# Gate coefficients by three masked products, and a query projection spread over the steps, in a fused convolution, memory, attention and scan kernel

## The chip, the cores and the metric

The kernel runs on one core of a Trainium2 chip. The metric is the device time of one execution in microseconds, and the number compared is the median of several runs. The engines are called by short names: PE is TensorE's products and PEld its weight loads, DVE is VectorE, ACT is ScalarE, POOL is GpSimd, SP is SyncE. Each has its own queue and works through it in order; they wait for each other on semaphores.

## The reference, cut to what matters

Four layers are applied one after the other to x, each with a residual. The change lies in the second one, a memory that is trained by gradient steps while it reads the input:

```python
q = _l2norm(jnp.einsum('btcd,de->btce', x, Wq))
...
def step(carry, x_t):
    params, mom = carry
    k = _l2norm(x_t @ Wk)
    v = x_t @ Wv
    lr = MAX_LR * jnp.mean(jax.nn.sigmoid(x_t @ w_lr), axis=1)
    forget = jnp.mean(jax.nn.sigmoid(x_t @ w_forget), axis=1)
    eta = jnp.mean(jax.nn.sigmoid(x_t @ w_eta), axis=1)
    g = grad_fn(params, k, v)
    ...   # new_mom = eta * m - lr * g ; new_p = p * (1 - forget) + new_mom
(paramsT, momT), _ = jax.lax.scan(step, (params0, mom0), jnp.swapaxes(x, 0, 1))
final = jax.tree.map(lambda p: jnp.mean(p, axis=0), paramsT)
return _mlp(final, q)
```

There are 16 steps. The memory is two blocks of 64 x 128 and 128 x 64 weights, one copy for each of 8 images. The keys k, the values v and the three gates are needed from step 0 on; the queries q only after the last step.

## The kernel before, in words

Everything is written in engine order by hand: one block for each engine, and the order of the lines in it is the order of its queue. The layers follow each other: the convolution, a group norm, the memory with its 16 steps t = 0 to 15, attention, and the scans. PSUM has eight banks of 512 columns, and the kernel gives each a fixed use at each time.

Ahead of the steps PE multiplies the normed input `xn` by `wk` (L1040), by the gate weights (L1045, six rows of output) and by `wv` (L1040 again). ACT squares the keys into `sq`, PE sums the squares with `square_sums` (L1051: eight products of 128 x 2 columns), ACT and DVE make the reciprocal norm, PE turns it (`turn_all`, L1057), and DVE multiplies it into the keys (`keys`, L717, the buffer `kbd`, of which `k_all` is the whole). The first step's keys are ready first, and then the first product of step 0 goes (`first_sum`, L1092).

A step is one chain of small products on PE: first layer up (L1092, or L1232 from the step before), down (`by_image`, L1116, products of 16 columns), second layer up (`by_halves`, L1107, 32 columns), down (L1116), then the backward chain (L1107, L1116), the turning of operands by the identity (`turn`, L1121), and the gradients of four weights (`gradient`, L1131). ACT takes results out of PSUM and makes GELU, square and tanh (L474, L475, L479, L489); DVE makes the arguments and slopes and updates the weights (L740, L747, L758, L763); POOL multiplies the old weights by what is kept of them (L330, L338) and makes slope factors (L344 to L356). `fill` and `keep_warm` are idle products: a matrix of zeros in bf16 times 512 columns, whose result nobody reads.

Step 0 has more in it, since neither the momentum nor old gradients exist yet. PE spreads the gate values to the partitions (`memory_coefficients`, L1075 to L1083: ten products out of `vals`), and DVE copies them out of PSUM (`coefficients`, L728 to L733: `eta_e`, `keep_e`, `eta_d`, `keep_d`, and the learning rate `lrn`). Then PE makes the query projection (`project(2, par("wq"), xn)`, L1040), ACT squares it (L497) and copies it to `qraw` (L502), PE sums the squares (L1051), DVE clamps them into `q_inv` (L810) and POOL raises them to the power -0.5 (L375). DVE spreads `q_inv` over columns in step 1 (L818, into `hf`), and after step 15 PE turns it and DVE multiplies it into `qraw`.

Of the kernel before, what the change touches and what calls it, by code (L numbers as in the profile page):

```python
# [35 lines left out]
POOL_SET = {"zero": 1, "inv512": 2, "xpad": 3, "bd": 5, "kv": 7, "scan": 11}  # L36
# [11 lines left out]
def _const_layout():  # L48
    at = 0
    for name, width in (("ident", P), ("pair_half", P), ("sum16", P), ("ones64", P), ("dup64", P),  # L50
                        ("same_pair", P), ("center", C), ("center_t", P), ("half_sel", 2 * P), ("tok_sel", J * P), ("gate_scale", 2),
                        ("eps", 1), ("head_sum", 2 * 32)):
        CONST_COLS[name] = (at, at + width)
        at += width
    return at
# [23 lines left out]
def conv_attn_scan_kernel(nc, xs_d, band_d, const_d, param_d, out_d):  # L79
    ctx = ExitStack()  # L80
    with ctx:
# [82 lines left out]
        vals = sb("vals", [6, J * NS])  # L164
        eta_e = sb("eta_e", [P, NS * 8])
# [134 lines left out]
        def _(pool):  # L300
# [24 lines left out]
            pool.memset(minus_half[:, :], -0.5).then_inc(sem("half_set"), 1)  # L325
            for t in range(NS):
# [98 lines left out]
        def _(act):  # L425
# [41 lines left out]
            act.wait_ge(sem("kbd_first"), 1)  # L467
            act.wait_ge(sem("h_cleared"), 1)
            act.activation(ps[:, 5, 0:P], k_all[:, 0:P], ACT.Copy).then_inc(sem("k_seed"), 1)
            for t in range(NS):  # L470
# [19 lines left out]

                hidden(0, "z0_done", "u0_ready", "z0_sq")
                evicted(h1bd[:, :], 5, 0, "h1_ps", "h1_ready")
                if t:
                    turned(6, 0, "w20_tp", "w20_d", -0.5)
                else:
                    act.wait_ge(sem("kq_done"), 2)
                    act.activation(sq[:, :, :], ps[:, 2:4, :], ACT.Square).then_inc(sem("kq_sq"), 1)  # L497
# [3 lines left out]
                else:  # L501
                    act.activation(qraw[:, :], psf[:, 2 * BANK:4 * BANK], ACT.Copy).then_inc(sem("qraw"), 1)  # L502
                evicted(rbd[:, :], 5, 0, "h2_ps", "r_ready")
                tanh(1, th1, "y1", "tanh1")
                if t:
                    turned(6, 1, "w11_tp", "w11_e")
                tanh(0, z_t0[:, 0, :], "y0", "tanh0")
# [92 lines left out]
        def _(dve):  # L600
# [63 lines left out]
            def group_norm(n):  # L664
# [29 lines left out]
                for j in range(J):  # L694
# [7 lines left out]
            dve.tensor_scalar(vals[:, :], gsum[:, :], cst("gate_scale", 6)[:, 0:1], cst("gate_scale", 6)[:, 1:2], ALU.mult, ALU.add)\  # L702
               .then_inc(sem("vals"), 1)
# [5 lines left out]
                            k_inv[:, :].unsqueeze(2).broadcast_to([P, 2 * J * BH, C])).then_inc(sem("k_spread"), 1)  # L709

# [3 lines left out]
            def keys(first, end):  # L714
                for b2 in range(BH):
                    s = slice(64 * b2, 64 * b2 + 64)
                    last = dve.tensor_tensor(kbd[:, :].rearrange("p (t j g w) -> p g t j w", t=NS, j=J, g=BH)[s, b2, first:end],  # L717
                                             kraw[s, :].rearrange("p (j t w) -> p t j w", j=J, t=NS)[:, first:end],
                                             psf[s, 2 * BANK:4 * BANK].rearrange("p (j t w) -> p t j w", j=J, t=NS)[:, first:end], ALU.mult)
                return last  # L720

            keys(0, 1).then_inc(sem("kbd_first"), 1)
            keys(1, NS).then_inc(sem("kbd_ready"), 1)

            def coefficients():
                dve.wait_ge(sem("coef_ps"), 1)
                for i, buf in ((0, eta_e), (1, keep_e)):
                    dve.tensor_copy(buf[:, :].rearrange("p (t j g) -> p g j t", t=NS, j=J),  # L728
                                    ps[:, 1, 128 * i:128 * i + 128].rearrange("p (g j t) -> p g j t", g=BH, j=J))
                for i, buf in ((0, eta_d), (1, keep_d)):  # L730
                    dve.tensor_copy(buf[:, :].rearrange("p (t j) -> p j t", t=NS),
                                    ps[:, 1, 256 + 64 * i:320 + 64 * i].rearrange("p (j t) -> p j t", j=J))
                dve.tensor_copy(lrn[:, :], ps[:, 1, 384:384 + NS]).then_inc(sem("coef_ready"), 1)  # L733
# [15 lines left out]
            for t in range(NS):  # L749
# [26 lines left out]
                if t:  # L776
# [18 lines left out]
                dve.scalar_tensor_tensor(z_p[:, 1, :], th1, -1.0, z_g[:, 1, :], ALU.add, ALU.mult).then_inc(sem("slope1"), 1)  # L795

# [11 lines left out]
                else:  # L808
                    dve.wait_ge(sem("kq_sum"), 2)
                    dve.tensor_scalar(q_inv[:, :], ps[:, 0, 2 * J * BH:4 * J * BH], 1e-24, None, ALU.max).then_inc(sem("q_squares"), 1)  # L810
# [5 lines left out]
                if t == 1:  # L816
                    dve.wait_ge(sem("q_inv"), 1)
# [8 lines left out]
            dve.wait_ge(sem("qraw"), 1)  # L826
# [148 lines left out]
        def _(pe):  # L975
# [45 lines left out]
            keep_warm(0, 8)  # L1021
# [7 lines left out]
            keep_warm(0, 6)  # L1029
# [18 lines left out]
            def square_sums(bank, col):  # L1048

                for i in range(2 * J):  # L1050
                    mm = pe.matmul(ps[:, bank, col + BH * i:col + BH * i + BH], sq[:, i // J, (i % J) * P:(i % J + 1) * P],  # L1051
                                   cst("ones64")[:, 0:P:64], start=True, stop=True)
# [16 lines left out]
            fill(0, 0, BANK, 2)  # L1069

            def memory_coefficients(part):

                if part == 0:
                    for j in range(J):
                        pe.matmul(ps[:, 1, 384:384 + NS], cst("tok_sel", 6)[:, j * P:(j + 1) * P], vals[:, j * NS:(j + 1) * NS],  # L1075
                                  start=(j == 0), stop=(j == J - 1))
                else:
                    i, gate = part - 1, 3 - part
                    for b2 in range(BH):
                        r = 3 * b2 + gate  # L1080
# [424 lines left out]
```

## Time and profile before

| what | us |
|---|---|
| three timed runs | 341.7, 343.35, 343.85 |
| their median | 343.35 |
| the profiled execution's own time | 343.77 |
| its span, first to last instruction | 341.9 |
| mean granted TensorE clock over the span | 0.904 of 2.4 GHz |

The span is what the trace's time axis covers; the 1.9 us between the span and the execution's own time lie outside it. The three runs differ by 2.15 us. The granted clock of TensorE has two levels, 1.00 (2.4 GHz) and 0.50 (1.2 GHz); a row that gives a number between them covers some time at either.

### The profile page before, as it was taken

The page shows a single profiled execution, that of the slowest core. Times are in us where ns is not written, and L with a number is a line of the kernel's source. Part 1 is how long each engine was busy: PE and PEld are TensorE (multiplying, and loading weights), DVE is VectorE, ACT ScalarE, POOL GpSimd, SP SyncE. Part 2 cuts the span into 40 slices and gives each one's busy share as a digit, 9 for nine tenths or more (in the row PEclk, how much of TensorE's full clock was granted, in tenths as well). Part 3 has the DMA queues.
Part 4 walks back from the last instruction along what each step waited for, and adds up shares of the span by engine and source line. Part 5 has one row for each costly group of instructions (what it writes and reads, how often), then busy time and mean ns, then how long its engine had stood idle before and what let it go on. Part 6 is the DMA issues. An engine that isn't in the chain of part 4 may idle for free.

```text
span 341.9 us, 7875 instructions
## 1 busy us (share of the span) xinstructions
PE 291.3 (85%) x3219; PEld 195.5 (57%) x3241; DVE 230.6 (67%) x432; ACT 147.5 (43%) x335; POOL 165.2 (48%) x232
## 2 busy tenths in 40 slices
PE   8699699799999999999999999979857768786563
PEld 3243357577777787777777777743335634224122
DVE  0914635124587778887787777765696998599964
ACT  2002481414355656555555565424126521985002
POOL 9800001555367788777777777600000662487501
PEclk9989996655699999999999999999999889969569
DMA  8100000000000000000000000000000000000001
GB/s 307 74 0 0 2 0 1 2 2 1 2 3 2 4 3 2 2 2 3 4 4 2 4 2 2 3 0 0 2 2 0 0 2 0 1 0 0 0 1 63
DMA packets 900, 4.29 MB, mean 13 GB/s; under 512 B 96, under 2 KB 96, under 8 KB 864
## 3 DMA queue, kind: packets, MB, share of 16 engines
q1 hardware_dynamic: 864, 3.78, 2.9%
q8 instruction: 26, 0.43, 0.5%
q14 instruction: 10, 0.08, 0.1%
HBM read 3.26 MB, written 0.52 MB: 11 GB/s over the span
## 4 chain that ended last, share of the span: by engine, by line
PE 64%; DVE 27%; issue 4%; ACT 4%; POOL 0%; DVEq 0%; ACTq 0%; POOLq 0%
PE ps L1121 15%; PE ps L1116 9%; PE ps L1131 7%; PE ps L1107 6%; PE ps L1005 4%; PE ps L1040 3%; PE ps L1092 3%; DVE arena_mem L740 3%; DVE rb L951 2%; PE ps L1057 2%; PE ps L1213 2%; DVE arena_att L866 2%; DVE arena_att L937 2%; PE ps L1265 1%; PE ps L1051 1%
## 5 line engine op out<-in xcount | busy, mean ns | idle before, releaser
L344 POOL TENSOR_SCALAR z_e<-z_sq 128x128 f32<-128x128 f32 x32 | 9.5, 298 | 75.1 <-ACT z_sq L475 74.0
L980 PE MATMUL ps<-zero 128*128 128x512 bf16 x128 | 34.8, 423 | 4.7 <-DVE uf L886 2.7
L740 DVE TENSOR_TENSOR arena_mem<-ps,arena_mem 128x512 f32<-128x512 f32 x48 | 31.5, 685 | 8.7 <-PE ps L1131 8.7
L484 ACT ACTIVATE arena_mem<-ps 128x512 f32<-128x512 f32 x45 | 26.9, 598 | 16.7 <-PE ps L1121 14.9
L330 POOL TENSOR_TENSOR arena_mem<-arena_mem,keep_e 128x512 f32<-128x512 f32 x32 | 33.4, 1042 | 0.0
L338 POOL TENSOR_TENSOR arena_mem<-arena_mem,keep_d 128x512 f32<-128x512 f32 x32 | 33.3, 1040 | 0.0
L1121 PE MATMUL ps<-const_sb,arena_mem 128*128 128x128 f32 x180 | 30.9, 296 | 0.0
L980 PEld LDWEIGHTS ps<-zero 128*128 128x128 bf16 x134 | 13.5, 108 | 25.3 <-issue 10.7
L1116 PE MATMUL ps<-act_u,arena_mem 128*64 128x16 f32 x512 | 21.4, 215 | 5.3 <-DVE arena_mem L740 3.3
L1116 PEld LDWEIGHTS ps<-act_u,arena_mem 128*64 128x64 f32 x512 | 18.7, 142 | 11.6 <-issue 11.6
L1131 PE MATMUL ps<-arena_mem 32*128 32x128 f32 x512 | 24.7, 312 | 0.0
L1121 PEld LDWEIGHTS ps<-const_sb,arena_mem 128*128 128x128 f32 x180 | 19.8, 146 | 2.8 <-issue 0.2
L1131 PEld LDWEIGHTS ps<-arena_mem 32*128 32x128 f32 x512 | 18.5, 200 | 4.2 <-issue 3.3
L758 DVE TENSOR_TENSOR ps<-ps,eta_d 128x512 f32<-128x512 f32 x30 | 20.7, 692 | 0.0
L758 DVE TENSOR_TENSOR ps<-ps,eta_e 128x512 f32<-128x512 f32 x30 | 20.7, 690 | 0.0
L388 POOL TENSOR_TENSOR arena_att<-arena_att 128x1024 f32<-128x1024 f32 x2 | 5.5, 2771 | 28.7 <-DVE arena_att L886 28.6
L747 DVE TENSOR_TENSOR arena_mem<-ps,arena_mem 128x512 f32<-128x512 f32 x16 | 11.1, 692 | 11.4 <-PE ps L1131 11.4
L474 ACT ACTIVATE act_u<-ps 128x128 f32<-128x128 f32 x32 | 8.9, 277 | 21.5 <-PE ps L1232 20.6
L347 POOL TENSOR_TENSOR z_f<-z_e,act_u 128x128 f32<-128x128 f32 x32 | 14.6, 457 | 4.8 <-POOL z_e L344 0.2
L814 DVE SCALAR_TENSOR_TENSOR arena_mem<-arena_mem,ps 128x128 f32<-128x128 f32 x16 | 4.6, 288 | 17.5 <-PE ps L1213 17.5
L1005 PE MATMUL ps<-arena_conv 128*128 128x512 f32 x24 | 12.2, 673 | 3.2 <-DVE arena_conv L633 3.2
L510 ACT ACTIVATE arena_mem<-ps,lrn 128x512 f32<-128x512 f32 x16 | 11.0, 687 | 8.2 <-PE ps L1121 8.2
(270 smaller groups left out, 685.6 us busy)
## 6 DMA issues: line engine op xcount, KB each, us to landing
param_sb<-param SPq DMA_DIRECT2D x1, 1001.5 KB, 8.7
const_sb<-const SPq DMA_DIRECT2D x1, 897.5 KB, 5.3
arena_conv<-band SPq DMA_DIRECT2D x1, 768.0 KB, 6.7
xs_sb<-xs SPq DMA_DIRECT2D x1, 512.0 KB, 3.5
out<-xh SPq DMA_DIRECT2D x2, 256.0 KB, 2.1
```

The lines of the kernel that those rows point to most:

```text
L330: pool.tensor_tensor(qe[:, m, :].rearrange("p (b d) -> p b d", b=8), we[:, m, :].rearrange("p (b d) -> p b d", b=8), keep_e[:, t * 8:(t + ...
L338: pool.tensor_tensor(by_pair(kept), by_pair(w), keep_d[:, t * J:(t + 1) * J].unsqueeze(2).broadcast_to([P, J, E1]), ALU.mult).then_inc(sem ...
L347: pool.tensor_tensor(z_f[:, i, :], z_e[:, i, :], act_u[:, i, :], ALU.mult).then_inc(sem("pool_link"), 1)
L484: act.activation(we[:, 1, :] if m == 1 else wd[:, m, :], ps[:, bank, :], ACT.Copy, scale=scale).then_inc(sem(cp), 1)
L740: dve.tensor_tensor(by_pair(w11 if m == 1 else we[:, m, :]), momentum(m), by_pair(qe[:, m, :]), ALU.add)\
L758: dve.tensor_tensor(v, v, eta, ALU.mult).then_inc(sem(f"scaled{m}"), 1)
L980: pe.matmul(ps[:, bank, :], zero_bf[:, 0:P], zero_bf[:, :], start=True, stop=True)
L1005: mm = pe.matmul(ps[:, m, :], bandv[:, q, d, m, :], xpad[:, q, :, d:d + C], start=(q == 0 and d == 0), stop=(q == 1 and d == 2))
L1107: mm = pe.matmul(ps[64 * h:64 * h + 64, bank, col + 32 * j:col + 32 * j + 32], w[:, P * j + 64 * h:P * j + 64 * h + 64], x[:, 32 * j:32 * ...
L1116: mm = pe.matmul(ps[64 * g:64 * g + 64, bank, col + n:col + n + W], w[:, P * j + 64 * g:P * j + 64 * g + 64], x[:, n:n + W], start=False, ...
L1121: return pe.transpose(ps[:, bank, col:col + P], x, ident)
L1131: mm = pe.matmul(ps[:, j, P * m:P * m + P], left[32 * j:32 * j + 32, :], right[32 * j:32 * j + 32, :], start=clear, stop=False, skip_group ...
```

## The change

The gate values are multiplied on DVE by a mask of 6 x 7 columns into `gate_vals`, and three products with constant left sides (`one_rows`, `half_rows`, `tok_rows`) then spread them, in place of ten products; they go to bank 6 in place of bank 1. The learning rate comes out as four columns for each step, of which DVE keeps a partition's own one by a mask and a sum (`lr_pairs`, `own_pair`). The query projection is cut in two halves `query(0)` and `query(1)`, the first ahead of step 0's first product and the second behind it, in banks 0 and 1. ACT squares and copies each half by itself, in two places of step 0. The sums of squares go one by one into steps 1 to 8, the clamp into step 9, the power in four parts into steps 10 to 13, the spreading over columns into step 14. The second half of the keys of the later steps is made after step 0's first argument. Idle products move: four before `turn_all` become one, two behind it go, seven new ones stand in step 0's gaps, one more between the key sums, and five more in the group norm ahead.

```diff
@@ ACT
+                def query(n):
+                    act.wait_ge(sem("kq_done"), n + 2)
+                    act.activation(sq[:, n, :], ps[:, n, :], ACT.Square).then_inc(sem("kq_sq"), 1)
+                    act.activation(qraw[:, n * BANK:(n + 1) * BANK], ps[:, n, :], ACT.Copy).then_inc(sem("qraw"), 1)
...
@@ DVE
+            dve.tensor_tensor(gate_vals[:, :, :], vals[:, :].unsqueeze(1).broadcast_to([6, 7, J * NS]),
+                              cst("gate_rows", 6).unsqueeze(2).broadcast_to([6, 7, J * NS]), ALU.mult).then_inc(sem("vals"), 1)
...
-                dve.tensor_copy(lrn[:, :], ps[:, 1, 384:384 + NS]).then_inc(sem("coef_ready"), 1)
+                link(dve.tensor_tensor(lr_pairs[:, :, :], ps[:, 6, 384:384 + J * NS].rearrange("p (j t) -> p j t", j=J),
+                                       cst("own_pair").unsqueeze(2).broadcast_to([P, J, NS]), ALU.mult))
+                dve.tensor_reduce(lrn[:, :], lr_pairs[:, :, :].rearrange("p j t -> p t j"), AX_X, ALU.add).then_inc(sem("coef_ready"), 1)
...
+                if t == 9:
+                    dve.wait_ge(sem("kq_sum"), 1 + 2 * J)
+                    dve.tensor_scalar(q_inv[:, :], ps[:, 5, 2 * P:2 * P + 2 * J * BH], 1e-24, None, ALU.max).then_inc(sem("q_squares"), 1)
...
-                if t == 1:
-                    dve.wait_ge(sem("q_inv"), 1)
+                if t == 14:
+                    dve.wait_ge(sem("q_inv"), 4)
@@ POOL
-                if t == 0:
-                    pool.wait_ge(sem("half_set"), 1)
+                if 10 <= t < 14:
+                    part = slice(4 * (t - 10), 4 * (t - 9))
...
-                    pool.tensor_tensor(q_inv[:, :], q_inv[:, :], minus_half[:, :], ALU.pow).then_inc(sem("q_inv"), 1)
+                    pool.tensor_tensor(q_inv[:, part], q_inv[:, part], minus_half[:, part], ALU.pow).then_inc(sem("q_inv"), 1)
@@ PE
-            keep_warm(0, 8)
+            keep_warm(0, 10)
...
-            keep_warm(0, 6)
+            keep_warm(0, 9)
...
-            square_sums(4, 0).then_inc(sem("kq_sum"), 1)
+            square_sums(4, 0, range(J))
+            fill(5, 0, BANK)
+            square_sums(4, 0, range(J, 2 * J)).then_inc(sem("kq_sum"), 1)
             project(6, par("wv"), xn).then_inc(sem("v_done"), 1)
...
-            fill(5, 0, BANK, 4)
+            fill(5, 0, BANK)
...
+            def query(n):
+                pe.matmul(ps[:, n, :], par("wq"), xn[:, n * BANK:(n + 1) * BANK], start=True, stop=True).then_inc(sem("kq_done"), 1)
...
+                for at, lhs, part in ((0, "one_rows", slice(0, 4)), (256, "half_rows", slice(4, 6)), (384, "tok_rows", slice(6, 7))):
+                    n = (part.stop - part.start) * J * NS
+                    mm = pe.matmul(ps[:, 6, at:at + n], cst(lhs, 6), gate_vals[:, part, :].rearrange("p a n -> p (a n)"), start=True, stop=True)
+                mm.then_inc(sem("coef_ps"), 1)
...
+                if 1 <= t <= 2 * J:
+                    if t == 1:
+                        pe.wait_ge(sem("kq_sq"), 3)
+                    square_sums(5, 2 * P, (t - 1,), False).then_inc(sem("kq_sum"), 1)
```

PE's queue at the start of step 0, before: behind the turned norms (L1057) stand two idle products, the first product (L1092), an idle one, and the gate products (L1075, L1081, L1083).

```order
L1057 MATMUL ps<-const_sb,nrm 128x128 x7
L1068 MATMUL ps<-zero 128x128
L985 MATMUL ps<-zero 128x512 x2
L1092 MATMUL ps<-kbd,arena_mem 64x32 [waits w10_new,kbd_first]
L1092 MATMUL ps<-kbd,arena_mem 64x32 x7
L985 MATMUL ps<-zero 128x512
L1075 MATMUL ps<-vals,const_sb 128x16 [waits vals]
L1075 MATMUL ps<-vals,const_sb 128x16 x3
L1116 MATMUL ps<-act_u,arena_mem 64x16 [waits u0_ready,w20_new,k_seed]
L1116 MATMUL ps<-act_u,arena_mem 64x16 x7
L1081 MATMUL ps<-vals,const_sb 128x64 x2
L1083 MATMUL ps<-vals,const_sb 128x64
```

The same place of PE's queue in the changed kernel, where the lines of `first_sum`, `by_image` and `by_halves` are L1101, L1125 and L1116, and L1085 is a half of the query projection.

```order
L1069 MATMUL ps<-const_sb,nrm 128x128 x7
L1082 MATMUL ps<-zero 128x128
L1085 MATMUL ps<-xn,param_sb 128x512 [waits gate_sig]
L1101 MATMUL ps<-kbd,arena_mem 64x32 [waits w10_new,kbd_ready]
L1101 MATMUL ps<-kbd,arena_mem 64x32 x7
L1085 MATMUL ps<-xn,param_sb 128x512
L1125 MATMUL ps<-act_u,arena_mem 64x16 [waits u0_ready,w20_new,k_seed]
L1125 MATMUL ps<-act_u,arena_mem 64x16 x7
L1094 MATMUL ps<-gate_vals,const_sb 128x256 [waits v_ready,vals]
L1094 MATMUL ps<-gate_vals,const_sb 128x128
L1094 MATMUL ps<-gate_vals,const_sb 128x64
L997 MATMUL ps<-zero 128x512 x2
```

The two halves of the projection took the places of the idle products, the gate products moved behind the first `by_image` altogether, and two idle products stand behind them.

PE's queue in the middle of step 0, before: the projection by `wq` and later the sums of its squares (L1051) stand between the products of the step.

```order
L1169 MATMUL ps<-kbd 128x128 [waits kbd_ready,w21_new]
L1040 MATMUL ps<-xn,param_sb 128x512 x2
L1116 MATMUL ps<-act_u,arena_mem 64x16 [waits u1_ready,v_added]
L1116 MATMUL ps<-act_u,arena_mem 64x16 x7
L1107 MATMUL ps<-rbd,arena_mem 64x32 [waits y1,r_ready,gram_lr,w_turned]
L1107 MATMUL ps<-rbd,arena_mem 64x32 x7
L1121 MATMUL ps<-const_sb,act_u 128x128
L1121 MATMUL ps<-const_sb,h1bd 128x128
L1121 MATMUL ps<-const_sb,rbd 128x128
L1121 MATMUL ps<-const_sb,kbd 128x128
L1051 MATMUL ps<-const_sb,sq 128x2 [waits kq_sq]
L1051 MATMUL ps<-const_sb,sq 128x2 x7
```

The same place in the changed kernel:

```order
L997 MATMUL ps<-zero 128x512 [waits w21_new]
L1179 MATMUL ps<-kbd 128x128 [waits kbd_ready]
L997 MATMUL ps<-zero 128x512
L1125 MATMUL ps<-act_u,arena_mem 64x16 [waits u1_ready,v_added]
L1125 MATMUL ps<-act_u,arena_mem 64x16 x7
L997 MATMUL ps<-zero 128x512 x3
L1116 MATMUL ps<-rbd,arena_mem 64x32 [waits y1,r_ready,gram_lr,w_turned]
L1116 MATMUL ps<-rbd,arena_mem 64x32 x7
L1130 MATMUL ps<-const_sb,act_u 128x128
L1130 MATMUL ps<-const_sb,h1bd 128x128
L1130 MATMUL ps<-const_sb,rbd 128x128
L1130 MATMUL ps<-const_sb,kbd 128x128
```

Projection and sums are gone from here, and five idle products stand between the step's own ones.

## Rows read from the trace of the kernel before

**Rows 1.** The page, 40 slices of the span: PE's busy tenths and the granted clock.

```profile
PE   8699699799999999999999999979857768786563
PEclk9989996655699999999999999999999889969569
```

**Rows 2.** Stretches: length, busy (x instructions) of PE, PEld, DVE, ACT, POOL; clock, DMA, GB/s.

```profile
53.00:54.00 1.00, 1.00 (x21) 0.97 (x20) 0.97 (x2) 0.00 (x0) 0.76 (x3) 1.00 0.00 0
54.00:55.00 1.00, 1.00 (x9) 0.97 (x8) 0.48 (x2) 0.28 (x1) 0.09 (x1) 0.62 0.00 0
61.00:62.00 1.00, 0.52 (x1) 0.00 (x0) 0.00 (x0) 0.45 (x1) 0.00 (x0) 0.97 0.00 0
64.00:65.00 1.00, 0.85 (x17) 0.82 (x18) 0.29 (x1) 0.39 (x3) 1.00 (x2) 0.74 0.00 0
87.00:88.00 1.00, 1.00 (x17) 0.93 (x16) 0.00 (x0) 0.41 (x1) 0.00 (x0) 0.50 0.00 0
91.00:92.00 1.00, 0.71 (x6) 0.44 (x7) 1.00 (x4) 0.45 (x2) 0.23 (x1) 0.61 0.00 0
110.00:200.00 90.00, 87.65 (x1561) 70.63 (x1570) 71.18 (x159) 53.51 (x158) 67.47 (x119) 1.00 0.01 3
```

**Rows 3.** Timeline, PE: step 0's first product, and the product that ends each step.

```profile
51.56 0.66 PE L1092 MATMUL ps<-kbd,arena_mem 128*64 128x32 f32 x16 [0.38 <-DVE kbd L717]
...
74.56 0.80 PE L1232 MATMUL ps<-a_lr,arena_mem 128*128 128x128 f32 x2
...
90.40 0.80 PE L1232 MATMUL ps<-a_lr,arena_mem 128*128 128x128 f32 x2
...
100.20 0.49 PE L1232 MATMUL ps<-a_lr,arena_mem 128*128 128x128 f32 x2
...
109.43 0.49 PE L1232 MATMUL ps<-a_lr,arena_mem 128*128 128x128 f32 x2
```

**Rows 4.** Chain of waits ahead of step 0 and in it: start, us, what.

```profile
45.26 1.88 PE ps L1051 x16
47.14 1.82 PE ps L1040 x4
48.96 0.86 PE ps L985 x4
...
52.48 1.06 PE ps L1075 x8
...
58.42 3.11 PE ps L1040 x4
61.55 1.02 ACT sq L497
...
66.03 3.21 PE ps L1051 x16
```

**Rows 5.** Chain of waits in steps 2 and 3.

```profile
98.18 0.59 PE ps L1092 x16
...
101.14 0.65 PE ps L1116 x16
...
105.14 0.59 PE ps L1107 x16
```

**Rows 6.** Timeline: DVE's spread of the key norms ahead of step 0.

```profile
48.33 0.69 DVE L708 COPY nrm<-k_inv 128x1024 f32<-128x1024 f32 x1
```

**Rows 7.** Timeline: the power and the spreading of the query norms, and the waits of POOL and DVE in a later step.

```profile
69.59 2.93 POOL L375 TENSOR_TENSOR q_inv<-q_inv,minus_half 128x16 f32<-128x16 f32 x1 [0.43 <-DVE q_inv L810]
89.22 0.69 DVE L818 COPY hf<-q_inv 128x1024 f32<-128x1024 f32 x1
100.33 1.29 DVE L740 TENSOR_TENSOR arena_mem<-ps,arena_mem 128x512 f32<-128x512 f32 x2 [0.52 <-PE ps L1131]
101.25 0.30 POOL L344 TENSOR_SCALAR z_e<-z_sq 128x128 f32<-128x128 f32 x1 [1.51 <-ACT z_sq L475]
```

More of the change, by code:

```diff
@@ L34 @@
 UP_BANKS = ((0, 1, 3, 7), (0, 1, 2, 3))
-POOL_SET = {"zero": 1, "inv512": 2, "xpad": 3, "bd": 5, "kv": 7, "scan": 11}
+POOL_SET = {"zero": 1, "inv512": 2, "xpad": 3, "bd": 5, "kv": 7, "half": 8, "scan": 12}
 ROWS_HIDDEN = (0, 2)
@@ L501, in _ @@
                 else:
-                    act.activation(qraw[:, :], psf[:, 2 * BANK:4 * BANK], ACT.Copy).then_inc(sem("qraw"), 1)
+                    query(0)
                 evicted(rbd[:, :], 5, 0, "h2_ps", "r_ready")
@@ L506, in _ @@
                     turned(6, 1, "w11_tp", "w11_e")
+                else:
+                    query(1)
                 tanh(0, z_t0[:, 0, :], "y0", "tanh0")
@@ L713, in _, with keys @@
             dve.wait_ge(sem("inv_tp"), 1)
[L714 to L723, printed above, removed]
+            def keys(b2, first, end):
+                s = slice(64 * b2, 64 * b2 + 64)
+                return dve.tensor_tensor(kbd[:, :].rearrange("p (t j g w) -> p g t j w", t=NS, j=J, g=BH)[s, b2, first:end],
+                                         kraw[s, :].rearrange("p (j t w) -> p t j w", j=J, t=NS)[:, first:end],
+                                         psf[s, 2 * BANK:4 * BANK].rearrange("p (j t w) -> p t j w", j=J, t=NS)[:, first:end], ALU.mult)
+            for b2 in range(BH):
+                keys(b2, 0, 1).then_inc(sem("kbd_ready"), 1)
+            keys(0, 1, NS).then_inc(sem("kbd_ready"), 1)
             def coefficients():
@@ L824, in _ @@
             updated(2, "w21_new", "g21", NS)
-            dve.wait_ge(sem("qraw"), 1)
+            dve.wait_ge(sem("qraw"), 2)
             dve.wait_ge(sem("inv_tp"), 2)
@@ L1046, in _, with square_sums @@
             mm.then_inc(sem("gate_done"), 1)
-            def square_sums(bank, col):
-                for i in range(2 * J):
+            def square_sums(bank, col, rows, clear=True):
+                for i in rows:
                     mm = pe.matmul(ps[:, bank, col + BH * i:col + BH * i + BH], sq[:, i // J, (i % J) * P:(i % J + 1) * P],
-                                   cst("ones64")[:, 0:P:64], start=True, stop=True)
+                                   cst("ones64")[:, 0:P:64], start=clear, stop=True, skip_group_check=not clear)
                 return mm
@@ L1136, in _ @@
                 if t == 0:
-                    fill(0, 0, BANK)
-                    pe.wait_ge(sem("vals"), 1)
-                    memory_coefficients(0)
+                    query(1)
                 elif t < NS - 1:
@@ L1221, in _ @@
                 else:
[L1222 to L1224 removed]
+                    pe.wait_ge(sem("qraw"), 2)
                 gradient(1, h1_lr, tok_raw[:, 1, :], t == 0).then_inc(sem("g11"), 1)
@@ L1412, in _constants @@
     put("center_t", center.T)
-    half = np.zeros((6, 2, BH, 64), np.float32)
-    tok = np.zeros((6, J, J, BH, W), np.float32)
+    half = np.zeros((6, BH, 64), np.float32)
+    tok = np.zeros((6, J, BH, W), np.float32)
+    rows = np.zeros((6, 7), np.float32)
     for b2 in range(BH):
-        half[3 * b2 + 2, 0, b2] = 1
-        half[3 * b2 + 1, 1, b2] = 1
-        for j in range(J):
-            tok[3 * b2, j, j, b2] = 1
-    put("half_sel", half.reshape(6, -1))
-    put("tok_sel", tok.reshape(6, -1))
+        half[3 * b2:3 * b2 + 3, b2] = 1
+        tok[3 * b2, :, b2] = 1
+        for n, gate in enumerate((2, 1)):
+            rows[3 * b2 + gate, 2 * n + b2] = 1
+            rows[3 * b2 + gate, 4 + n] = 1
+        rows[3 * b2, 6] = 1
+    put("half_rows", half.reshape(6, -1))
+    put("tok_rows", tok.reshape(6, -1))
+    put("one_rows", np.ones((6, P)))
+    put("gate_rows", rows)
+    put("own_pair", i[:, None] // 32 == np.arange(J)[None])
     one = [(-MAX_LR / W * GRAD_SCALE / 2, -MAX_LR * GRAD_SCALE / 2), (-0.5 / W, 0.5), (0.5 / W, 0.5)]
```

66 lines of the change are left out of this document (26 added, 40 removed).

## The prediction

> **What bounds the kernel now.** I read the granted clock of the page first. It dips in two places: slices 6 to 10, which are the start of the memory's steps, and the last third [rows 1]. The change touches only the first. Then I read short stretches there, to find the edges. The clock falls to 1.2 GHz early in 54 to 55 us, comes back at 61, falls again in the middle of 64 to 65 and comes back late in 91 to 92; from there the steps run at 1.00 (110 to 200 us stands for them) [rows 2]. So some 6 us and some 27 us are run at half the clock, and they cover nearly all of step 0, all of step 1 and the start of step 2. PE is not idle ahead of the first fall: it is busy 1.00 of the microsecond before it, but with products of 16 to 64 columns. Ahead of the rise at 61 it ran the query projection, 512 columns wide, for 3.11 us; ahead of the fall at 64.5 it waited for ACT (the square of the queries, 1.02 us, and what stands behind it) [rows 2, 4].
>
> Third, the timeline between the products that end each step. Step 0 goes from 51.56 to 74.56, which is 23.00 us; step 1 takes 15.84, step 2 takes 9.80 and step 3 takes 9.23 us [rows 3]. Steps 1 and 3 have the same products, so 15.84 against 9.23 is the price of the clock: 6.61 us a step, a factor of 1.72. The chain of waits runs on PE in steps 2 and 3 nearly throughout, so what is added to PE there counts in full. In step 0 the chain has work that a later step lacks: gate products, the projection (3.11), the square on ACT (1.02), the sums of squares (3.21) [rows 4].
>
> **The change part by part.** *Ahead of step 0.* `turn_all` waits behind four idle products of 0.86 us together, which the chain holds until 49.82, although DVE's spread ends at 48.33 + 0.69 = 49.02 [rows 4, 6]. Three of the four go (0.65), and one is added between the key sums (0.22): 0.4 us earlier. The linked gate values may cost DVE 0.1 of it. Bounds 0 and -0.5; I take **-0.4**. The five more idle products of the group norm stand where PE waits for DVE and end before it is done, so nothing; if they don't, 0.2 each.
>
> *Step 0, at full clock.* I add PE's pieces in the new order. `first_sum` is 0.59 [rows 5]. `query(1)` is two records of the four that take 1.82, so 0.91 [rows 4]. `by_image` is 0.65 [rows 5]. The gate products are 448 columns in all instead of ten products: by columns from 0.91 for 512 they take 0.80; by records, six at the 1.06 / 8 of the narrow ones, also 0.80 [rows 4]. Two idle products are 0.43. `by_halves` is 0.59 [rows 5]. Idle, gram, idle: 0.22 + a quarter of 0.91 + 0.22 = 0.66. `by_image` 0.65. Three idle products 0.65. That is 5.93 us. From `by_halves` on `rbd` the step is that of a later step, from 105.14 to 109.43, 4.29 us [rows 3, 5]. Sum 10.2. Two joints may add to it. ACT now squares and copies the first half ahead of `rbd`, two halves of the 1.02 us row or 1.0 us in all; it starts when the second hidden layer is ready, and PE spends `by_image` and three idle products on it meanwhile (1.3), so at most some 0.2 is left. The second half stands ahead of the tanh that POOL's first slope waits for, so the turning of that slope comes perhaps 0.2 late. I take 10.5, with 9.9 (idle products that overlap) and 12.0 (both halves of ACT's work, 2.0 us, not covered by 0.5 of PE's) as ends. Against 23.00 that is **-12.5**.
>
> *Step 1 and step 2.* At full clock step 1 takes 9.23 instead of 15.84, **-6.6**, and step 2 9.23 instead of 9.80, **-0.6**.
>
> *What is moved into the steps.* Each of steps 1 to 8 gets one sum of squares: two of the sixteen records that take 1.88 us, 0.235 us, on PE, in the chain [rows 4]. Eight are **+1.9**; if their weight loads hide behind the turning products ahead of them, +0.9. The clamp in step 9 is small and stands where DVE waits for PE. The power is cut to four parts of a quarter of 2.93, 0.73 us, and POOL waits 1.51 us for ACT at each step's end, so nothing; if a part costs as much as the whole, 4 x (2.93 - 1.51) = 5.7 us of lateness on POOL, of which the kept weights would pass on a part, say 2 [rows 7]. DVE's spread of 0.69 stands in step 14 between the last slope and the weight update, where DVE waits 0.52 at full clock: **+0.2**, at most 0.7 [rows 7]. After step 15 nothing new is late.
>
> Sum: -0.4 - 12.5 - 6.6 - 0.6 + 1.9 + 0.2 = -18.0 us. Against the profiled execution's 343.77 (span 341.9) that gives **325.8 us**. That execution lies 0.4 above the median of the three runs, which differ by 2.15 among themselves, so I move nothing for it. The rest of the kernel keeps its length, but its dips of the clock late in the span [rows 1] may fall otherwise after an earlier start: 1.5 us either way.
>
> **The rule that speaks against it.** From 110 to 200 us the clock stayed at 1.00 through steps in which 20 of some 100 products (counted in the code) are turnings [rows 2]. The Trainium skill, page "TensorE: Matmul & The Clock Gate", section "Part 4: PE-mode transpose", says that a product in transpose mode doesn't count as busy for the clock gate. By that the second half of step 0, with eight turnings among small products, would fall to 1.2 GHz in spite of idle products ahead of it, which is the first rival below; the trace speaks against it, since later steps have the same second half and keep the clock.
>
> **The rivals.** *The clock falls in step 0 all the same.* For it: the fall at 54 came with PE fully busy, so filling gaps alone need not hold it [rows 2]. Against it: the new step 0 has 512-column products (a half of the projection, two, one, one and three idle ones) where the old one had only narrow ones. Price: from the second `by_halves` on, 0.59 + 0.66 + 0.65 + 0.65 + 4.29 = 6.8 us at a factor of 1.72, +4.9; step 1 at half clock, +6.6 (and 0.2 for its sum); step 2 +0.6. Result 325.8 + 12.3 = **338 us**, still faster.
>
> *It falls and stays down longer* (the other side). The rise at 91.8 came after 27 us at half clock with PE busy 1.00 (87 to 88 stands for it) [rows 2], so a busy engine is not sure to bring it back. Steps 1 to 8 now hold a sum of squares of 2 columns, which only thins them. Each further step at half clock costs 6.6: one more gives 344.7, no change; two more give **351 us**, slower. It decides from the second step on.
>
> *The change doesn't do what it says, ACT becomes the bound of step 0.* If the squares and copies of both halves, 2.0 us, lie on the path, and POOL's powers cost 2, the time is 329.8. The copies' places behind the hidden layer and behind tanh speak against it.
>
> **How the numbers follow.** The clock holds: 0.80, of which the ACT case takes 0.08. It falls as before: 0.15. It stays down longer: 0.05. The likeliest gives 325.8. Its own bounds: below, -0.6 for step 0, -1.0 for the sums, -1.5 for the late dips, not all together, 322.5; above, +1.5 for step 0, +2 for POOL, +1.5 for the dips, 331. I take 322 to 331.5, which leaves out the two clock cases. Differences under 1% (3.4 us) can't be told from no change here. Faster by over 1% is under 339.9: 0.80 and most of 0.15, so 0.93; within 1% 0.03; slower 0.04.
>
> **What would show it.** Right: a granted clock of 1.00 from the key projection to the end of the steps; step 0 near 10.5 us and step 1 near 9.5 from `first_sum` and from one L1244 to the next; steps 1 to 8 some 0.2 longer than steps 9 to 13; POOL's four powers near 0.7 us each. Wrong: any stretch at 0.50 between 45 and 75 us, or ACT's `qraw` copies as what `by_halves` waits for.

## The result, and the profile after

The changed kernel takes **324.85 us** (median of four executions, 323.63 to 327.0), the kernel before on the same chip 342.74 (341.7 to 343.85): ratio **0.948, 95% interval 0.942 to 0.955**. 325.8 had been forecast, with 322.0 to 331.5 around it. Every ratio here is taken over the executions within 1.5% of the fastest of their kernel. The profiled execution is the longest of the four, 327.0 us with a span of 325.2 and a mean granted clock of 0.941, so what is read from its last third is on the high side.

The page of the changed kernel, 40 slices, answers to [rows 1]: PE's busy tenths and the granted clock.

```profile
PE   8699799999999999999999998898667599693582
...
PEclk9979999999999999999999999999999969787559
```

The dip of slices 6 to 10 is gone; the dips of the last third are still there. Stretches of the changed kernel, columns as in [rows 2]:

```profile
45.00:54.00 9.00, 9.00 (x71) 5.80 (x71) 6.30 (x12) 6.96 (x11) 1.07 (x3) 1.00 0.00 1
54.00:55.00 1.00, 1.00 (x9) 0.51 (x7) 0.65 (x4) 0.00 (x0) 0.00 (x0) 1.00 0.00 0
62.00:65.00 3.00, 2.98 (x53) 2.35 (x49) 2.54 (x6) 1.47 (x5) 2.32 (x5) 1.00 0.00 0
110.00:190.00 80.00, 79.53 (x1395) 63.29 (x1395) 62.51 (x141) 46.95 (x139) 63.61 (x110) 1.00 0.01 3
```

The clock is 1.00 in all of them, and PE has no gap where it had one. From 51.20 to 62.04, all of step 0, it is busy 10.84 us of 10.84. The timeline of PE, as [rows 3]: step 0's first product, and those that end steps 0, 1, 2 and 3.

```profile
51.20 0.66 PE L1101 MATMUL ps<-kbd,arena_mem 128*64 128x32 f32 x16
...
62.04 0.49 PE L1244 MATMUL ps<-a_lr,arena_mem 128*128 128x128 f32 x2
...
71.38 0.49 PE L1244 MATMUL ps<-a_lr,arena_mem 128*128 128x128 f32 x2
...
81.01 0.49 PE L1244 MATMUL ps<-a_lr,arena_mem 128*128 128x128 f32 x2
...
90.36 0.49 PE L1244 MATMUL ps<-a_lr,arena_mem 128*128 128x128 f32 x2
```

Step 0 takes 10.84 us in place of 23.00, step 1 9.34 in place of 15.84, step 2 9.63 in place of 9.80, step 3 9.35 in place of 9.23. The chain of waits of the changed kernel (start, us, what), in step 0, its end, and steps 1 and 2; it answers to [rows 4, 5]:

```profile
51.27 0.59 PE ps L1101 x16
51.85 1.05 PE ps L1085 x2
52.91 0.57 PE ps L1125 x16
53.48 1.01 PE ps L1094 x6
54.50 0.54 PE ps L997 x2
55.04 0.59 PE ps L1116 x16
...
56.96 0.75 PE ps L997 x3
57.71 0.59 PE ps L1116 x16
...
62.11 0.42 PE ps L1244 x2
...
65.82 0.12 PE ps L1063 x2
...
77.70 0.02 POOLq L358
77.72 0.43 issue
78.15 0.47 POOL z_p L359
```

Step 0 is a chain of PE's own products: the projection's second half (L1085), the gate products (L1094), idle products (L997). ScalarE's square is no longer in it. The sum of squares in step 1 (L1063) costs 0.12. Two waits are new: in step 2 POOL's queue stands for 0.43 us ahead of the slope product, and in step 10 DVE's does. The chain there:

```profile
151.90 0.02 DVEq L813
151.92 0.40 issue
```

POOL's timeline, as [rows 7]: two of the four parts of the power, and the wait of the next step's first slope work.

```profile
155.04 1.03 POOL L379 TENSOR_TENSOR q_inv<-q_inv,minus_half 128x4 f32<-128x4 f32 x1
...
156.94 0.30 POOL L347 TENSOR_SCALAR z_e<-z_sq 128x128 f32<-128x128 f32 x1 [0.87 <-ACT z_sq L479]
...
164.62 1.02 POOL L379 TENSOR_TENSOR q_inv<-q_inv,minus_half 128x4 f32<-128x4 f32 x1
...
166.17 0.30 POOL L347 TENSOR_SCALAR z_e<-z_sq 128x128 f32<-128x128 f32 x1 [0.53 <-ACT z_sq L479]
```

A quarter of the power takes 1.02 us, a third of the whole's 2.93, and POOL still waits 0.5 to 0.9 us for ACT behind it: it is hidden.

The whole account, profiled execution against profiled execution, each difference read from the products that end a step:

| stretch | before, us | after, us | difference | forecast |
|---|---|---|---|---|
| ahead of step 0 | 51.56 | 51.20 | -0.36 | -0.4 |
| step 0 | 23.00 | 10.84 | -12.16 | -12.5 |
| step 1, with one sum of squares | 15.84 | 9.34 | -6.50 | -6.6 + 0.235 |
| step 2, with one sum | 9.80 | 9.63 | -0.17 | -0.6 + 0.235 |
| steps 3 to 8, six sums | 6 x 9.23 | 6 x 9.345 | +0.69 | 6 x 0.235 |
| steps 9 to 14 | 55.36 | 55.71 | +0.35 | +0.2 |
| behind the last step product | 130.96 | 132.41 | +1.45 | 0, 1.5 either way |

That is -16.7, and 343.77 - 327.0 is 16.77. Behind the steps the clock stood at 1.2 GHz for 28.2 us before and for 35.2 after.

### The profile page after: what moved, and what is told of

Its sections match the earlier page's. It is cut to its first block, busy times and chain, and to the rows that moved or that the text cites. A ratio compares the mean times of both kernels' runs of the same rounds, so it can differ in the third digit from the quotient of the medians.

```text
span 325.2 us, 7887 instructions
## 1 busy us (share of the span) xinstructions
PE 283.1 (87%) x3234; PEld 184.2 (57%) x3234; DVE 230.7 (71%) x434; ACT 147.7 (45%) x337; POOL 166.8 (51%) x235
## 4 chain that ended last, share of the span: by engine, by line
PE 67%; DVE 25%; issue 4%; ACT 3%; POOL 0%; DVEq 0%; POOLq 0%; ACTq 0%
PE ps L1130 14%; PE ps L1125 9%; PE ps L1140 6%; PE ps L1116 6%; PE ps L992 4%; PE ps L1017 4%; PE ps L1101 3%; DVE rb L963 3%; PE ps L1052 2%; PE ps L1244 2%; DVE arena_att L878 2%; DVE arena_att L949 2%; PE ps L1227 2%; PE ps L997 2%; PE ps L1277 2%
## 5 line engine op out<-in xcount | busy, mean ns | idle before, releaser
L992 PE MATMUL ps<-zero 128*128 128x512 bf16 x139 | 37.8, 425 | 3.8 <-DVE uf L898 2.5
L1130 PE MATMUL ps<-const_sb,arena_mem 128*128 128x128 f32 x180 | 29.5, 286 | 0.0
L992 PEld LDWEIGHTS ps<-zero 128*128 128x128 bf16 x139 | 14.2, 108 | 26.2 <-issue 11.8
L1140 PE MATMUL ps<-arena_mem 32*128 32x128 f32 x512 | 23.0, 295 | 0.0
L1125 PEld LDWEIGHTS ps<-act_u,arena_mem 128*64 128x64 f32 x512 | 17.9, 137 | 8.3 <-issue 8.1
L1125 PE MATMUL ps<-act_u,arena_mem 128*64 128x16 f32 x512 | 20.6, 211 | 0.5 <-DVE arena_mem L750 0.2
L1130 PEld LDWEIGHTS ps<-const_sb,arena_mem 128*128 128x128 f32 x180 | 18.9, 141 | 2.6
L1140 PEld LDWEIGHTS ps<-arena_mem 32*128 32x128 f32 x512 | 17.1, 185 | 3.8 <-issue 3.0
L1017 PE MATMUL ps<-arena_conv 128*128 128x512 f32 x24 | 12.2, 673 | 3.0 <-DVE arena_conv L641 3.0
L405 POOL TENSOR_TENSOR arena_mem<-kbd,silu_ex 128x512 f32<-128x512 f32 x4 | 7.9, 1984 | 12.4 <-DVE silu_ex L941 12.4
```

The source lines that it names most:

```text
L992: pe.matmul(ps[:, bank, :], zero_bf[:, 0:P], zero_bf[:, :], start=True, stop=True)
L1017: mm = pe.matmul(ps[:, m, :], bandv[:, q, d, m, :], xpad[:, q, :, d:d + C], start=(q == 0 and d == 0), stop=(q == 1 and d == 2))
L1125: mm = pe.matmul(ps[64 * g:64 * g + 64, bank, col + n:col + n + W], w[:, P * j + 64 * g:P * j + 64 * g + 64], x[:, n:n + W], start=False, ...
L1130: return pe.transpose(ps[:, bank, col:col + P], x, ident)
L1140: mm = pe.matmul(ps[:, j, P * m:P * m + P], left[32 * j:32 * j + 32, :], right[32 * j:32 * j + 32, :], start=clear, stop=False, skip_group ...
```

## The experiments

Each kernel was executed four times, and the one with three idle products and late squares six times, beside the kernel before on the same chip. The executions of one kernel can differ in whether TensorE's clock falls in the first steps, so they are given one by one where they do. Only the profiled execution shows where it falls; of the others the mean granted clock over the whole span is known, which holds the dips of the last third as well.

**Without step 0's idle products.**

```diff
                     memory_coefficients()
-                    fill(7, 0, BANK, 2)
...
-                    fill(7, 0, BANK)
                     pe.wait_ge(sem("kbd_ready"), 4)
                     pe.matmul(ps[:, 7, 0:P], k_now, k_next, ...)
-                    fill(2, 0, BANK)
...
-                    fill(2, 0, BANK, 3)
                     pe.wait_ge(sem("w_turned"), 3)
```

> The changed kernel without the seven idle products in step 0. Theory (the idle products keep the clock at 2.4 GHz): the clock falls to 1.2 GHz in step 0 and stays there into step 2; step 0 takes about 15 us in place of 10.84, step 1 15.8 in place of 9.34, and the time is 324.9 + 11 = about 336 us. Rival (the query projection in two halves, and the wait for ACT that went, keep it): the clock stays at 1.00, step 0 gets 0.5 to 1.5 us shorter, and the time is about 324 us.

Measured: 334.06, 334.55, 336.56 and 341.27 us at mean clocks of 0.902, 0.912, 0.912 and 0.888; median 335.55, ratio 0.982 (0.971 to 0.993). The clock fell in every one. The stretches of it around the fall, columns as above:

```profile
53.00:54.50 1.50, 1.30 (x27) 1.00 (x23) 1.41 (x8) 1.22 (x4) 0.55 (x2) 1.00 0.00 0
54.50:55.70 1.20, 0.68 (x17) 0.67 (x18) 0.29 (x1) 1.20 (x5) 1.11 (x3) 1.00 0.00 0
55.70:62.00 6.30, 6.30 (x72) 4.71 (x72) 0.58 (x2) 2.44 (x7) 4.15 (x6) 0.50 0.01 3
```

Where the idle products stood PE is busy 1.30 us of 1.50 and 0.68 of 1.20, and then the clock is at 1.2 GHz. It stays there for 23.9 us, through step 1 (16.06 us), although PE is busy all the time. Step 0 takes 12.67 us in it, so 10.3 of the 12.2 us that step 0 gained are there without the idle products; these give the other 1.8 and keep steps 1 and 2 from taking 16.06 and 10.25. By the medians, all else that the change does is worth 7 us with the clock down, and the idle products 11 more.

**The idle products alone, in the kernel before.** The same seven, at the same places of the old order.

```diff
                     memory_coefficients(2)
+                    fill(0, 0, BANK, 2)
...
+                    fill(0, 0, BANK)
                     pe.wait_ge(sem("kbd_ready"), 1)
...
                     project(2, par("wq"), xn).then_inc(sem("kq_done"), 1)
+                    fill(0, 0, BANK)
...
+                    fill(0, 0, BANK, 3)
                     pe.wait_ge(sem("w_turned"), 3)
```

> The kernel before with the seven idle products in step 0 and nothing else of the change. Theory (the idle products keep the clock): 1.00 throughout, step 0 about 16 us in place of 23.0, step 1 9.2 in place of 15.85, time 342.7 - 14 = about 329 us. Rival (idle products alone are too few beside the narrow gate products and the wait for ACT): the clock falls as before, step 0 23.5 to 24.5 us, step 1 15.8, time 343 to 344.5 us.

Measured: 335.92, 331.53, 331.6 and 350.61 us (clocks 0.922, 0.941, 0.941, 0.876), median 333.76, ratio 0.975 (0.964 to 0.985). It lies between the two. The profiled execution is that of 335.92: the clock still falls, at 53.2, ahead of the first of the seven and in the ten narrow gate products, but is back after 6.8 us; it falls again at 66.9, behind the sums of squares, and is back after 6.8 us. Step 1 takes 10.13. The page's row of the clock:

```profile
PEclk9989996959999999999999999999999959788559
```

In the two executions of 331.5 us the mean clock is 0.941, no lower than in the changed kernel, so there it may have held; no trace shows it.

Taken together, as medians: before 342.5, idle products alone 333.8, the rest alone 335.6, both 324.9. With the rest alone the clock fell in four of four executions, with the idle products alone in at least two of four, with both in none of the first four. And not all of the gain is the clock's: the 331.5 us of idle products alone are 7 us above the changed kernel, as the kernel without them is 7 us below the one before. That much the rest of the change seems to be worth without the clock; by the chains that is above all the projection, ACT's square and the sums of squares, which no longer stand in step 0.

**The query's sums, clamp, power and spread back in steps 0 and 1.**

```diff
-                if 1 <= t <= 2 * J:
...
-                    square_sums(5, 2 * P, (t - 1,), False).then_inc(sem("kq_sum"), 1)
...
+                    pe.wait_ge(sem("kq_sq"), 3)
+                    square_sums(2, 0, range(2 * J)).then_inc(sem("kq_sum"), 1)
                     pe.wait_ge(sem("coef_ready"), 1)
```

> The changed kernel with the query's sums of squares, clamp, power and spreading back in steps 0 and 1, all at once. Theory (the move is worth only what stands on PE's chain): the clock stays at 1.00; step 0 gets 1.9 us longer, steps 1 to 8 lose 0.12 each, POOL's whole power of 2.9 us makes step 1 up to 1 us longer; time 324.9 + 1 to 2 = 326 to 327 us. Rival (the move is what keeps the clock, since sixteen records of 2 columns stand in a row otherwise): the clock falls in step 0 or 1, time 333 to 337 us.

Measured: 343.51, 324.48, 344.47 and 329.6 us (clocks 0.885, 0.951, 0.884, 0.931). Where the clock held, in one of the four, the time is that of the changed kernel; in two nearly all is lost again; the one of 329.6 us lies between, and by its mean clock was down for less long. The chain of the profiled execution, where it fell at 61.5 us:

```profile
58.41 0.59 PE ps L1130 x4
58.99 1.68 PE ps L1063 x16
...
61.80 1.00 PE ps L1101 x16
```

The x16 are eight products of two columns each, since such a float32 product shows as two records. They are 1.68 us of work with hardly a column in it, and 0.8 us behind their end the clock falls, with PE busy 10.20 us of the 10.20 from the start of step 0; the next first layer takes 1.00 us in place of 0.59. Up to there PE's products differ from the changed kernel's by these eight alone. Steps 1 and 2 took 15.85 us each. Spreading the sums therefore buys next to nothing by itself, as far as the one execution with the clock up shows; what it buys is that the clock doesn't fall.

**Ten gate products instead of three**, of the same data.

```diff
-                for at, lhs, part in ((0, "one_rows", slice(0, 4)), (256, "half_rows", slice(4, 6)), (384, "tok_rows", slice(6, 7))):
...
+                for k in range(6):
+                    pe.matmul(ps[:, 6, 64 * k:64 * k + 64], cst("one_rows" if k < 4 else "half_rows", 6), gate_vals[:, k, :], ...)
+                for j in range(J):
+                    mm = pe.matmul(ps[:, 6, 384 + NS * j:384 + NS * j + NS], cst("tok_rows", 6), gate_vals[:, 6, NS * j:NS * j + NS], ...)
```

> The changed kernel with the gate products cut into ten again (six of 64 columns, four of 16), same data. Theory (their number costs PE time, the clock holds): twenty records of 0.13 us in place of 1.0 us, 1.6 us more on step 0's chain, time 326.5 us. Rival (narrow products make the clock fall again): step 0 about 14 us, step 1 15.8, time about 335 us. No change at all if step 0 waits for ACT or DVE there.

Measured: 339.64, 325.75, 326.62 and 327.01 us (clocks 0.908, 0.951, 0.942, 0.951), ratio 0.955 (0.948 to 0.963). The chain of the profiled one, in which the clock fell at 57.1:

```profile
53.21 1.48 PE ps L1093 x12
54.68 0.85 PE ps L1095 x8
...
57.58 0.98 PE ps L1127 x16
```

Ten products take 2.33 us for 1.01, and the three executions with the clock up are 1.2 to 2.4 us above the changed kernel's 324.6 (next run). In one of four the clock fell, 1.6 us behind the longer narrow stretch and again with PE busy throughout; that this stretch is the reason is likely beside none of eight in the changed kernel, but four executions don't show it.

**The changed kernel again.**

> The changed kernel itself once more, for more executions of it: in how many does TensorE's clock hold through step 0? If the change holds it whatever the execution, every one shows a mean granted clock of 0.94 to 0.95 and 323.6 to 327.0 us, as the four so far. The rival, that it only makes the fall rarer as in the run with the query work put back (two of four), shows one or more at 0.88 to 0.91 and 334 to 345 us.

Measured: 324.74, 323.69, 324.64 and 324.53 us, clocks 0.941 to 0.947; ratio 0.946 (0.944 to 0.949). With the first four, eight of eight kept the clock. The profiled one begins step 0 at 50.46, has the steps as above to 0.02 us, and 130.95 us behind them, as before the change: the 1.45 of the table is the execution's, not the change's.

**Only the three idle products behind h2**, and **only the four ahead of it.** The first takes out the first three `fill` calls of the diff of the run without any, the second the last.

> Of step 0's seven idle products only the three behind the second hidden product (h2) stay; the four ahead of it (two behind the gate products, one each before and after the key product of step 1) go. Theory: the thin stretch of step 0 is its front, from the gate products (six rows of 128) to z1, and the idle products there hold the clock; so it falls as without any, at 55 to 58 us, and the time is 333 to 341 us. Rival: TensorE's wait for y1 and r behind h2 is the thin stretch, or any three idle products are enough; then the clock stays at 2.4 GHz, step 0 gets about 0.7 us shorter (10.1), and the time is 323.5 to 325 us.

> The other half: the four idle products in step 0's front stay, the three behind h2 go. Theory: the clock holds at 2.4 GHz, the products by r start when r is ready and not 0.35 us after it, step 0 takes 10.5 us for 10.84, and the time is 324.5 us (323 to 326.5). Rival: the stretch behind h2 matters as much, the clock falls there, at 58 to 62 us, and the time is 333 to 341 us.

Measured: 325.51 us (324.73 to 326.3) with the last three, 323.95 (323.83 to 326.88) with the first four; the clock held in all eight executions. The theory that the front of step 0 alone is the thin stretch fell: with three idle products behind it and none in front the clock held four times. Step 0 took 10.29 us with the last three and 10.85 with the first four, where 10.1 (if the clock held) and 10.5 had been expected. The chain with the last three, whose front is shorter by the idle products:

```profile
53.18 1.01 PE ps L1094 x6
54.20 0.59 PE ps L1116 x16
...
56.06 0.59 PE ps L997 x2
```

The chain with the first four, from the square of the query's first half:

```profile
54.47 0.49 ACT sq L497
54.96 0.49 ACT qraw L498
55.45 0.18 ACT rbd L493
...
55.80 0.51 ACT sq L497
56.32 0.49 ACT qraw L498
56.80 0.21 ACT z_t L483
...
57.09 0.31 POOL z_t L356
...
57.54 0.47 POOL z_p L359
```

Here PE has room behind h2, and the step is not shorter, since the chain has moved to ACT: two squares and two copies of the query projection (0.5 us each) stand ahead of the tanh that POOL's slope needs. This is the third rival of the prediction. The three idle products behind h2 stand in time that ACT and POOL need anyway, while those in front delay the second hidden layer, and with it ACT's query work.

**The idle products ahead of step 0 as they were.**

```diff
-            keep_warm(0, 10)
+            keep_warm(0, 8)
...
-            keep_warm(0, 9)
+            keep_warm(0, 6)
...
             square_sums(4, 0, range(J))
-            fill(5, 0, BANK)
...
-            fill(5, 0, BANK)
             pe.wait_ge(sem("kraw"), 1)
```

> The idle products of the stretch ahead of step 0 as they were in the kernel before (8 and 6 and none among the key sums, for 10 and 9 and two), the rest as changed. Theory: the chain ahead of step 0 loses at most the two 0.22 us that lie on it and gains nothing else, and the clock of step 0 is set by step 0's own idle products: 324.5 us (323 to 327), step 0 at 10.84 us at 2.4 GHz. Rival: the idle products ahead are part of what holds the clock; without them it falls at 49 to 56 us, and the time is 333 to 345 us.

Measured: 325.06 us (323.83 to 325.45), step 0 10.85 us, clock held in four of four. No part of those products in it shows.

**Zero products in the last 25 us.**

```diff
             for bp in range(B // 2):
+                if bp:
+                    hold(4, (0, 3, 5, 12)[bp])
                 pe.wait_ge(sem("pool_sum"), bp + 1)
...
             for wc in range(NWC):
+                if wc < NWC - 1:
+                    hold(7, (9, 9, 8)[wc])
```

`hold` is `fill` without clearing the bank.

> The changed kernel with the same means put where its clock still falls: 46 zero products that add nothing to the sums, in TensorE's waits of the last 25 us (3, 5 and 12 between the sums over images, 9, 9 and 8 ahead of the first three row sums). Theory, that TensorE's occupancy is what holds the clock: it stays at 2.4 GHz from about 286 us to the end, the last four row sums, which run after the last scan on VectorE, take 2.0 us for 3.99, and the time is 322.7 us for 324.6. Rival: nothing on the path to the end is TensorE's there or the zero products delay the row sums by as much; then 324 to 326.5 us.

Measured: 324.4 us (323.67 to 324.55), clocks 0.967 to 0.974. The page's row of the clock:

```profile
PEclk9989999999999999999999999999999799659999
```

The clock is up in the last 30 us, as it was meant to be, and nothing is gained. The row sums show why. Timeline of this kernel: zero products (L1381), row sums (L1398), and the two sums on DVE (L966) that the last row sums wait for:

```profile
299.12 2.11 PE L1381 MATMUL ps<-zero 128*128 128x512 bf16 x9
301.07 1.98 PE L1398 MATMUL ps<-arena_conv,const_sb 128*128 128x512 f32 x2
...
306.59 1.43 DVE L966 TENSOR_TENSOR arena_conv<-arena_conv,rb 128x576 f32<-128x576 f32 x2
306.63 1.91 PE L1381 MATMUL ps<-zero 128*128 128x512 bf16 x8
308.37 3.80 PE L1398 MATMUL ps<-arena_conv,const_sb 128*128 128x512 f32 x4
```

The same row sums (L1390) in the changed kernel, in its profiled execution of 324.74 us, at 1.2 GHz:

```profile
300.25 2.17 PE L1390 MATMUL ps<-arena_conv,const_sb 128*128 128x512 f32 x2 [1.58 <-POOL arena_conv L422]
...
307.59 1.43 DVE L966 TENSOR_TENSOR arena_conv<-arena_conv,rb 128x576 f32<-128x576 f32 x2
308.41 3.99 PE L1390 MATMUL ps<-arena_conv,const_sb 128*128 128x512 f32 x4 [2.34 <-DVE arena_conv L966]
```

The last row sums take 3.80 us against 3.99: these products hardly run faster at twice the clock, and the rest of that stretch waits for DVE. And the zero products stand in the way, as the rival had it: in the changed kernel the last row sums begin 0.82 us behind the start of DVE's sums, here 1.78 us behind it, since eight zero products are still ahead of them. So as placed they cost 1.0 us for the 0.2 that the clock gives back; fewer of them were not tried. Low clock costs something only where the clock is what bounds the products.

**The two squares out of step 0's chain**, with the first four idle products, and then with the last three.

```diff
                 def query(n):
                     act.wait_ge(sem("kq_done"), n + 2)
-                    act.activation(sq[:, n, :], ps[:, n, :], ACT.Square).then_inc(sem("kq_sq"), 1)
...
+                if t == 0:
+                    act.wait_ge(sem("qraw"), 2)
+                    for n in range(2):
+                        act.activation(sq[:, n, :], qraw[:, n * BANK:(n + 1) * BANK], ACT.Square).then_inc(sem("kq_sq"), 1)
```

> The run without the three idle products behind h2, and the two squares of the query projection (0.49 us each on ScalarE) taken out of step 0's chain, to ScalarE's wait at the turn to step 1, where it was idle for 1.21 us. Theory: once the idle products behind h2 are gone, step 0 is bound by ScalarE's query work and GpSimd's slope, not by TensorE, which is why it stayed at 10.8 us; with the squares gone it takes 10.1 to 10.4 us, the clock holds, and the time is 323.5 us for 323.95. Rival: the chain is set elsewhere and step 0 stays at 10.8, or the squares now delay step 1's first activation: 324 to 325 us.

> The run with the last three idle products alone (step 0 at 10.28 us, no four in front) with the two squares of the query projection at the turn to step 1 as well. Theory: without the front's idle products z1 comes earlier, and without the squares ScalarE is out of the chain, so that TensorE's own work and the waits of the chain through r are left: step 0 at 9.9 to 10.2 us, 1.0 to 1.3 us under the step as changed at 2.4 GHz, and the time 0.6 to 1.0 us under the changed kernel's 324.6, which is less than its start and tail vary. Rival: with three the clock is near its fall, and less work ahead of it tips it: 333 to 341 us in one execution or more.

Measured with the first four: step 0 10.57 us for 10.85, time 325.07 us (324.83 to 325.17). With the last three: step 0 10.03 us, inside what was expected; times 324.82 to 325.98 in five executions and 341.52 at a clock of 0.883 in the sixth. ACT's squares were in the chain, but 0.3 to 0.8 us of step 0 don't show in the time: the step begins between 49.3 and 51.3 us in the profiled executions of all these runs, and 130.8 to 133.1 us follow the last step product. And the shortest step 0 is one in which the clock can fall.

**Only the two idle products behind the gate products.**

> Of the seven idle products only the two right behind the gate products stay. If about three are what it takes (none: the clock fell in four of four; three or four: it held in four of four), two leave it at the edge: it falls in one to three of four executions, 333 to 341 us when it does and 323.5 to 325 when not. If any handful holds it: 323.5 to 325 us in all.

Measured: 327.05, 326.88 and 327.12 us (clock 0.941), and 341.74 (0.883). By the number of idle products in step 0, the clock fell in four of four executions with none, in one of four with two, in none of eight with three or four (ACT's squares in their place), and in none of eight with the changed kernel's seven. These are counts of four to eight executions; by them two, three and seven can't be told apart.

## Why the prediction was right

*What bounds the kernel.* Right for step 1, whose loss was the clock's, and for a part of step 0's. With the idle products taken out the clock falls again in every execution and 11 of the 18 us are gone; idle products alone give 9 (median), or 11 in the executions in which the clock may have held. The other 7 are what the rest of the change takes out of the chain. In step 0 the rest is the larger part, 10.3 of 12.2 us; the prediction has both in the one term of that step, and says nowhere how much of it is the clock's.

*Ahead of step 0*, -0.4: measured -0.36. The profiled executions differ there by up to 2 us, so this term can't be told from none.

*Step 0*, 10.5 us: 10.84. Its parts: the gate products take 1.01 for 0.80, the half of the projection 1.05 for 0.91, and the two idle products behind the gates 0.54 for 0.43. The joints with ACT, put at 0.3, are nothing while PE has idle products to run, and become the chain when the last three are gone.

*Steps 1 and 2* without the clock's fall, -6.6 and -0.6: 9.345 us is the length of a step with a sum of squares, so step 1 gave 6.61 back. Step 2 would have given its 0.57 and lost 0.28 to the wait of POOL's queue.

*Sums of squares*, +1.9: mis-sized by two. Each costs 0.115, +0.9 in all, which was the low bound and its reason: in step 1 the two weight loads run from 65.55 to 65.85 us, and the turning products ahead of them until 65.83.

*Power in four parts*, nothing: right, though a part takes 1.02 us for 0.73. *Spread in step 14*, +0.2: nothing to be seen, 0.95 us from its end product to the next step's first, as 0.94 in step 0. *Not in the sum:* the queue's waits in steps 2 and 10, +0.28 and +0.35.

The errors: step 0 +0.34, the queues +0.63, the sums -1.0, the spread -0.2, the end +1.5, together +1.3, and the profiled execution is 1.2 above 325.8. The median of the second four executions, 324.6, lies as far below; the profiled one of them hasn't the last of these errors and begins step 0 0.74 us earlier. So the mechanism was right, and that 325.8 came so close is in part luck: the queues' waits, which are not in the sum, and the sums of squares, put twice too high, partly cancel.

*The rivals.* The clock falling all the same, 338 us: 334 to 342 us is what most kernels show in which it did. Staying down one step longer, 344.7: the run with the query work put back has 343.51 in its profiled execution, with steps 1 and 2 both at half clock. Both mechanisms exist; the change as made avoids them. That ACT becomes the bound showed only once PE's idle products behind h2 went, and cost 0.3 us, not 4. Through 110 to 190 us, with 20 turnings among some 90 products a step, the clock stayed at 1.00. So the rule of the Trainium skill, page "TensorE: Matmul & The Clock Gate", section "Part 4: PE-mode transpose", that a transpose doesn't count as PE-busy in the same way, did not decide here; a stretch of turnings alone was not tried.

What stays open: how large the margin is. With seven idle products no fall was seen in eight executions, with three and less work on ACT one in six. What in PE's work decides was not settled: of two stretches expected to matter, neither alone did.

## What to carry to other kernels

Look at the granted clock by stretch before looking at waits. A short run of narrow products (eight of two columns, ten on six rows) took 1.7 and 2.3 us here, and where the clock fell behind it the execution was 5 to 20 us longer: in four of the five profiles that show a fall in the first steps, the clock stayed down for 24 to 38 us, although PE was then busy for 98% of the time or more. Wide idle products in the waits beside them were cheap insurance here, and were best put where PE waited for others anyway; keep more of them than one profile seems to need, since one execution doesn't show how near the fall is. Before holding a clock up somewhere, see that the products there run faster with it.

## What the runs showed that was not expected

- A record of the row sums of 128x512 in float32 takes 1.09 us at 1.2 GHz and 1.07 to 1.09 at 2.4 (medians; 3.99 and 3.80 us for four records), while two records of the feature products, 512 columns as well (L1353), take 1.07 us at 2.4 GHz in the changed kernel and 2.00 at 1.2 in the run with zero products at the end. The row sums read their moving operand with a stride of the padded rows; whether that is the reason was not tried.
- GpSimd's power of 128x4 takes 1.01 to 1.03 us and of 128x16 2.93. If its time is a straight line in the columns, about 0.4 us is paid for each call, which is an estimate from these two sizes.
- A queue that stands for 0.40 to 0.43 us, in step 2 on POOL and in step 10 on DVE. Step 2 takes 9.61 to 9.63 us in every profiled execution of a kernel with the query's sums in the steps, unless the clock was down there; step 10 takes 9.57 to 9.59 in every one, and 9.22 in each of the two runs that have that work in steps 0 and 1. Transfers of the instruction queues lie within a microsecond of both; that they are the cause is not shown.
